# Attention maxima over 1024 columns from two double PSUM banks, and block transposes on VectorE in place of TensorE transposes

## The edit

A maximum is taken over 1024 columns, straight out of two neighbouring banks (`wide`), one such double bank for each query head, negated in the same instruction. The three parts of the maxima, in float32 and padded to four, are transposed in 32x32 blocks by VectorE (`turn_max`) between the two maxima of step 6; eight DMAs per pair instead of two bring them to `q_op`. `weigh_values` takes the columns in another order, so that VectorE's block transpose of the sums (`turn_sums`, step 1) gives the layout that the rest wants; the TensorE transposes and the three ScalarE copies per pair go. The moments of the second feed-forward part that were taken at once in a step of the last loop body are spread, one instruction group per step. At the entry of the loop two dummy matmuls of 512 columns stand after each of the last score tiles, where two of 128 columns stood.

```diff
+        wide = [ctx.enter_context(nc.psum_tensor(f"wide{n}", [P, 1024], f32)) for n in range(2)]
+        banks = [wide[n // 2][:, 512 * (n % 2):512 * (n % 2) + 512] for n in range(4)]
+        banks += [bank(f"bank{n}") for n in range(4, 8)]
         gate_b, up_b = (banks[0], banks[2]), (banks[1], banks[3])
         tr_b, y_b, q_b, k_b = banks[4], banks[5], banks[6], banks[7]
-        a_b, t_b, pv_b, misc_b = banks[0:3], banks[3:6], banks[6], banks[7]
+        t_b, pv_b = banks[4:7], banks[7]
...
-            return q % GROUP, q // GROUP
+            return GROUP - 1 - q // 2, q % 2
...
-            return GROUP - 1 - q % GROUP, q // GROUP
+            return q // 2, q % 2
...
+            def m_to_operand(K, slot):
+
+                sp.wait_ge(m_turned, at(1, K, 1))
                 for g in range(GROUP):
-                    sp.dma_start(q_op[HALF * g + MAXROW:HALF * g + MAXROW + MPARTS, slot, :].bitcast(f32)
-                                 .rearrange("a (t p) -> a t p", p=P),
-                                 m_rows[MPARTS * TILES * g:MPARTS * TILES * (g + 1), par, :]).then_inc(m_in, 16)
-
-            m_to_operand(0, 0, 0)
+                    rows = q_op[HALF * g + MAXROW:HALF * g + MAXROW + MPARTS, slot, :].bitcast(f32).rearrange(
+                        "a (t b i) -> a t b i", b=BLOCKS, i=SQ)
+                    for b in range(BLOCKS):
+                        sp.dma_start(rows[:, :, b, :], m_rows[SQ * b:SQ * b + SQ, g, :]).then_inc(m_in, 16)
...
-                wait_alone(pool, m_max, at(1, K, 1))
-                pool.tensor_scalar(m_neg[:, :, :], m16[:, par, :, :], -1.0, None, ALU.mult).then_inc(m_split, 1)
-                wait_alone(pool, m_split, at(5, K, 1))
-                pool.tensor_copy(m_parts[:, par, :, 0, :], m_neg[:, :, :]).then_inc(m_split, 1)
-                wait_alone(pool, m_split, at(5, K, 2))
-                pool.tensor_tensor(m_res[:, :, :], m_neg[:, :, :], m_parts[:, par, :, 0, :],
-                                   ALU.subtract).then_inc(m_split, 1)
-                wait_alone(pool, m_split, at(5, K, 3))
-                pool.tensor_copy(m_parts[:, par, :, 1, :], m_res[:, :, :]).then_inc(m_split, 1)
-                wait_alone(pool, m_split, at(5, K, 4))
-                pool.tensor_tensor(m_parts[:, par, :, 2, :], m_res[:, :, :], m_parts[:, par, :, 1, :],
-                                   ALU.subtract).then_inc(m_split, 1)
+                wait_alone(pool, a_used, at(2 * TILES, K, 2 * TILES))
+                if not (isinstance(K, int) and K == 0):
+                    wait_alone(pool, m_turned, at(1, K, 0))
+                pool.tensor_copy(m_hi[:, :, :], m_neg[:, par, :, :]).then_inc(m_split, 1)
+                wait_alone(pool, m_split, at(MSTEPS, K, 1))
+                pool.tensor_tensor(m_res[:, :, :], m_neg[:, par, :, :], m_hi[:, :, :], ALU.subtract).then_inc(m_split, 1)
+                pool.tensor_copy(m_parts[:, :, 0, :], m_hi[:, :, :]).then_inc(m_split, 1)
+                wait_alone(pool, m_split, at(MSTEPS, K, 3))
+                pool.tensor_copy(m_mid[:, :, :], m_res[:, :, :]).then_inc(m_split, 1)
+                wait_alone(pool, m_split, at(MSTEPS, K, 4))
+                pool.tensor_tensor(m_parts[:, :, 2, :], m_res[:, :, :], m_mid[:, :, :], ALU.subtract).then_inc(m_split, 1)
+                pool.tensor_copy(m_parts[:, :, 1, :], m_mid[:, :, :]).then_inc(m_split, 1)
...
-            def max_rows(K, par):
-                act.wait_ge(m_ps, at(1, K, 1))
-                act.activation(m_rows[:, par, :], misc_b[:, :].bitcast(bf16)[0:MCOLS, 0:P], ACT.Copy
-                               ).then_inc(m_sb, 1)
-
-            def sums_out(J, par):
-                act.wait_ge(o_ps, at(1, J, 1))
-                act.activation(o_s[:, par, :, :, :],
-                               misc_b[:, :].rearrange("p (c q e) -> p c q e", c=4, q=4)[:, :, :, 0:VW],
-                               ACT.Copy).then_inc(o_sb, 1)
-
-            def pv_out(J, par):
-                act.wait_ge(pv_done, at(1, J, 1))
-                act.activation(o_t[:, par, :], pv_b[:, :], ACT.Copy).then_inc(pv_sb, 1)
-
...
-                            if i == 2 and q == 1 and not (first and u == 0):
-                                sums_out(J - 1, (u - 1) % 2)
-                            if i == 6 and q == 1 and not (last and u == SLOTS - 1):
-                                max_rows(J + 1, (u + 1) % 2)
-                        if i == 0 and not (first and u == 0):
-                            pv_out(J - 1, (u - 1) % 2)
...
+            def ahead_moments(i, pair, h):
+
+                if i == 0:
+                    if later(pair, h, 2):
+                        dve.wait_ge(f3.xhat, at(2, pair, h - 1))
+                    dve.wait_ge(f3.src, at(2, pair, h + 1))
+                if i < TPC:
+                    step = dve.bn_stats(st6[:, h, i, :], x_n[:, h, i, :])
+                    if i == TPC - 1:
+                        step.then_inc(f3.ln, 1)
+                elif i == TPC:
+                    dve.wait_ge(f3.ln, at(4, pair, 2 * h + 1))
+                    for m in range(TPC):
+                        step = dve.bn_aggr(mv[:, h, m, :], st6[:, h, m, :])
+                    step.then_inc(f3.ln, 1)
...
-            def row_maxima(K, par, st, quarters=range(2 * GROUP)):
-
-                for q in quarters:
-                    n = 4 * st + q
-                    dve.wait_ge(a_ready, at(32, K, n + 1))
-                    g, half = other_quarter(q)
-                    dve.tensor_reduce(mx[:, par, g, st, half:half + 1], a_b[n % 3][:, :], AX.X, ALU.max
+            def row_maxima(K, par, st, heads=range(GROUP)):
+
+                for g in heads:
+                    dve.wait_ge(a_ready, at(2 * TILES, K, 2 * st + g + 1))
+                    dve.tensor_reduce(m_neg[:, par, g, st:st + 1], wide[g][:, :], AX.X, ALU.max, negate=True
                                       ).then_inc(a_used, 1)
...
+            def turn_max(K):
+
+                dve.wait_ge(m_split, at(MSTEPS, K, MSTEPS))
+                if not (isinstance(K, int) and K == 0):
+                    dve.wait_ge(m_in, at(16 * MLOADS, K, 0))
+                dve.transpose(m_rows[:, :, :].rearrange("p g i -> p (g i)"),
+                              m_parts[:, :, :, :].rearrange("p g a t -> p (g a t)")).then_inc(m_turned, 1)
+
+            def turn_sums(J, par):
+
+                dve.wait_ge(pv_done, at(1, J, 1))
+                if not (isinstance(J, int) and J < 2):
+                    dve.wait_ge(xm_added, at(1, J, -1))
+                dve.transpose(o_s[:, par, :, :, :].rearrange("p g t e -> p (g t e)"), pv_b[:, :]).then_inc(o_sb, 1)
...
-                        if not (last and u + n >= SLOTS):
-                            row_maxima(J + n, (u + n) % 2, st)
-                            if st == TILES - 1:
-                                whole_maxima(J + n, (u + n) % 2)
-                        if i == 3 and not (first and u == 0):
+                        maxima = not (last and u + n >= SLOTS)
+                        if maxima:
+                            row_maxima(J + n, (u + n) % 2, st, [0])
+                        if i == 1 and not (first and u == 0):
+                            turn_sums(J - 1, (u - 1) % 2)
+                        if i == 2 and not (first and u == 0):
                             reciprocals(J - 1, (u - 1) % 2)
-
-                        if last and i == 4 and u in AHEAD_CHUNK:
-                            ffn_moments(f3, *AHEAD_CHUNK[u])
+                        if i == 6 and not (last and u == SLOTS - 1):
+                            turn_max(J + 1)
+                        if maxima:
+                            row_maxima(J + n, (u + n) % 2, st, [1])
+
+                        if last and u in AHEAD_CHUNK:
+                            ahead_moments(i, *AHEAD_CHUNK[u])
...
+            def keep_busy(n):
+
+                for _ in range(n):
+                    mm(pv_b[:, :], ident_b[:, :], warm[:, :], start=True, stop=True)
...
-                if not (isinstance(K, int) and K == 0 and idx < 3):
-
-                    pe.wait_ge(a_used, at(32, K, (-1, 0, -2)[idx] if idx < 3 else idx - 2))
                 g, half = other_quarter(q)
+                if half == 0 and not (isinstance(K, int) and K == 0 and st == 0):
+
+                    pe.wait_ge(a_used, at(2 * TILES, K, 2 * st + g - 1))
                 rows = slice(HALF * g, HALF * g + MAXROW)
-                mm(a_b[idx % 3][:, :], q_op[rows, slot, P * st:P * st + P],
-                   k_op[rows, slot, 512 * half:512 * half + 512], start=True, stop=True).then_inc(a_ready, 1)
+                i = mm(wide[g][:, 512 * half:512 * half + 512], q_op[rows, slot, P * st:P * st + P],
+                       k_op[rows, slot, 512 * half:512 * half + 512], start=True, stop=True)
+                if half == 1:
+                    i.then_inc(a_ready, 1)
...
-                    pe.wait_ge(m_in, at(16 * GROUP, J, 16 * GROUP))
```

(197 more changed lines are left out.)

## The program it belongs to

```python
x = x + 0.5 * ffn(layernorm(x), w_gate, w_up, w_down)          # silu(gate) * up, hidden size 384
x = x + attn(layernorm(x), Wq, Wk, Wv, memory, memory_norm, memory_weight)
x = x + 0.5 * ffn(layernorm(x), w_gate, w_up, w_down)
# in attn: 16 query heads and 8 key/value heads of width 8, sequence 1024
scores = einsum('bsnd,btnd->bnst', q4, k4) * scale
probs = softmax(scores, axis=-1)
a_dot = einsum('bnst,btnd->bsnd', probs, v4)
a_mem = (elu(q) @ memory / (elu(q) @ memory_norm)[..., None])
out = a_dot * (1.0 - w) + a_mem * w
```

## Baseline

| | before |
|---|---|
| median of 3 runs (range) | 1010.07 us (1007.08 to 1010.46) |
| profiled execution, its time / its span | 1005.64 us / 1003.8 us |
| TensorE (PE) matmuls, busy share of the span | 938.7 us, 94% |
| VectorE (DVE) | 781.9 us, 78% |
| ScalarE (ACT) | 652.4 us, 65% |
| GpSimd (POOL) | 153.1 us, 15% |
| mean granted TensorE clock | 0.917 of full |
| the chain that ended last: PE / ACT | 79% / 15% |

### Its profile

One profiled execution on the slowest core, in us unless ns is written; L12 is line 12 of the kernel. 1 busy time (PEld: TensorE's weight loads), 2 busy tenths in 40 slices (PEclk: granted clock), 3 DMA queues, 4 the chain that ended last, 5 costly groups with the idle time before them and its releaser, 6 DMA issues.

```text
span 1003.8 us, 18161 instructions
## 1 busy us (share of the span) xinstructions
PE 938.7 (94%) x5212; PEld 415.8 (41%) x5212; DVE 781.9 (78%) x1476; ACT 652.4 (65%) x1347; POOL 153.1 (15%) x496
## 2 busy tenths in 40 slices
PE   7999999999999999999999999999999999998998
PEld 5566644333333333333333333333333333332565
DVE  4787786588888888898888888888888885530475
ACT  3566404477777777777777777777777765456442
POOL 6333310011111111111111111111111110111130
PEclk9999955599999999999999999999999995566999
DMA  3233310000000000000000000000000000000011
GB/s 93 75 105 104 106 32 23 23 23 23 23 23 24 24 25 28 30 25 22 22 22 22 22 23 29 31 26 22 22 22 22 22 24 1 2 1 1 22 31 33
DMA packets 24596, 31.36 MB, mean 31 GB/s; under 512 B 2800, under 2 KB 17392, under 8 KB 24560
## 3 DMA queue, kind: packets, MB, share of 16 engines
q1 hardware_dynamic: 23872, 30.32, 9.6%
q10 hardware_dynamic: 688, 0.59, 0.2%
HBM read 21.73 MB, written 8.39 MB: 30 GB/s over the span
## 4 chain that ended last, share of the span: by engine, by line
PE 79%; ACT 15%; issue 3%; DVE 2%; DMA 0%; POOL 0%; ACTq 0%; DVEq 0%
PE bank L948 28%; PE bank L936 25%; ACT probs L600 14%; PE bank L903 5%; PE bank L842 4%; PE bank L853 4%; PE bank L843 4%; PE bank L968 2%; DVE mx L741 1%; PE bank L878 1%; PE bank L867 1%; PE bank L831 1%; PE bank L868 1%; PE bank L870 1%; PE bank L957 1%
## 5 line engine op out<-in xcount | busy, mean ns | idle before, releaser
L741 DVE TENSOR_REDUCE mx<-bank 128x1 f32<-128x512 f32 x1024 | 636.2, 684 | 112.2 <-PE bank L903 108.3
L600 ACT ACTIVATE probs<-bank 128x512 f32<-128x512 f32 x1024 | 535.7, 603 | 204.2 <-PE bank L936 204.1
L936 PE MATMUL bank<-q_op,k_op 36*128 36x512 f32 x1024 | 400.8, 478 | 49.4 <-ACT probs L600 46.9
L903 PE MATMUL bank<-k_op,q_op 33*128 33x512 f32 x1024 | 405.6, 485 | 2.8 <-DVE mx L741 2.7
L936 PEld LDWEIGHTS bank<-q_op,k_op 36*128 36x128 f32 x1024 | 182.3, 199 | 360.5 <-ACT probs L600 290.8
L948 PE MATMUL bank<-probs,v 128*32 128x512 f32 x2048 | 299.4, 660 | 0.0
L903 PEld LDWEIGHTS bank<-k_op,q_op 33*128 33x128 f32 x1024 | 182.2, 199 | 14.7 <-DVE mx L741 9.6
L656 DVE SCALAR_TENSOR_TENSOR gated<-th,bank 128x512 f32<-128x512 f32 x48 | 32.7, 680 | 68.8 <-ACT th L531 68.5
L948 PEld LDWEIGHTS bank<-probs,v 128*32 128x32 f32 x2048 | 41.7, 111 | 69.1 <-ACT probs L600 67.7
L531 ACT ACTIVATE th<-bank 128x512 f32<-128x512 f32 x48 | 28.6, 595 | 44.8 <-PE bank L843 44.7
L438 POOL TENSOR_TENSOR r_mix<-r_sum,omw 128x16 f32<-128x16 f32 x32 | 7.1, 221 | 317.8 <-DVE r_sum L771 317.8
(11 more groups left out here) (85 smaller groups left out, 460.2 us busy)
## 6 DMA issues: line engine op xcount, KB each, us to landing
q_op<-q_spill SPq DMA_DIRECT2D x64, 128.0 KB
k_op<-k_spill SPq DMA_DIRECT2D x128, 64.0 KB
q_spill<-q_p SPq DMA_DIRECT2D x8, 512.0 KB, 3.7
x_n<-x SPq DMA_DIRECT2D x8, 256.0 KB, 3.0
x_r<-x SPq DMA_DIRECT2D x8, 256.0 KB, 3.3
k_spill<-k_p SPq DMA_DIRECT2D x8, 256.0 KB, 3.9
out<-out_c SPq DMA_DIRECT2D x8, 256.0 KB, 2.3
q_op<-m_rows SPq DMA_DIRECT2D x64, 12.0 KB
```

The costliest lines, as they stand in the source:

```text
L600: act.activation(probs[:, i % 2, 2 * g + half, :], t_b[(4 * i + q) % 3][:, :], ACT.Exp, scale=SM_SCALE).then_inc(p_ready, 1)
L741: dve.tensor_reduce(mx[:, par, g, st, half:half + 1], a_b[n % 3][:, :], AX.X, ALU.max).then_inc(a_used, 1)
L903: mm(a_b[idx % 3][:, :], q_op[rows, slot, P * st:P * st + P], k_op[rows, slot, 512 * half:512 * half + 512], start=True, stop=True).then_i ...
L936: mm(t_b[idx % 3][:, :], k_op[rows, u, P * i:P * i + P], q_op[rows, u, 512 * half:512 * half + 512], start=True, stop=True).then_inc(t_rea ...
```

## On the chip

The edit cost 32.8% of the run time.

| | before | after |
|---|---|---|
| median | 1009.54 us (4 runs) | 1340.49 us (1339.55 to 1340.59, 4 runs) |
| ratio, 95% interval | | 1.328 [1.326, 1.331] |
| profiled execution, time / span | 1005.64 / 1003.8 us | 1340.45 / 1338.7 us |
| mean granted TensorE clock | 0.917 | 0.577 |
| the loop: from its first scores to the first matmul behind it | 157.6 to 932.1 us | 161.5 to 1268.0 us |

The account below looks back on a forecast made before the run. The loop of 32 pairs was taken as bound by TensorE's order. Pairs of 36.4 us against 22.7 add 425 us, less some 39 for earlier slow stretches: near 1395, or 1375 with parts at the full clock; range 1080 to 1410.

Parts of the forecast that it names:

- the forecast's pair of 36.4 us: One loop pair at the lower clock: 33.6 us of steps plus about 2.8 of waiting, against 22.7 before; +425 us.
- some 20 us were taken off for parts of the loop at the full clock: In the loop: some parts would run at the full clock, bringing the time from near 1395 to 1375 us.
- The wait for the DMAs: Before each next pair: eight issues on SyncE take 6.4 us, so TensorE waits 4.7 us, about 2.8 at the lower clock.
- A wait of over 2 us in every pair should hold most of the loop at 4.2 us a step: In the loop: TensorE's repeated waits keep the clock low, making a pair's steps 33.6 us.
- the forecast's way to the other side: The eight issues overlap or land in time, transposes go, the fall at 824 us is spared: about 955 us; faster 0.17.
- the transposes that go as 25 us saved: TensorE's stream in the loop loses some 0.6 us a pair for the sums and 0.2 for the maxima.
- a short shortage: In the kernel before: TensorE busy only 1.47 of 2 us, then the clock at 0.50 for some 70 us.
- The step itself: One step of TensorE's loop cycle: 2.74 us at the full clock, 4.2 at the lower, left as it is.

## Afterwards

### Why the forecast came out, and where its reasons did not

**The main cause.** The changed kernel takes 1340.5 us instead of 1009.5 because TensorE ran nearly the whole attention loop at 0.50 of its clock, the 1.2 GHz level: a step of the loop took 4.07 us instead of 2.74. Both kernels enter the loop at 0.50. The kernel before got the full clock back at 199 us, right behind its first transposes of the sums on TensorE, and kept it up to 824 us. The change did two things to that, and each alone is shown to keep the loop slow:

- It took those transposes out. With TensorE's two new waits taken away and nothing put back, the kernel took 1285.2 us, at 0.50 through 940 us of the loop in all of which TensorE was busy. With four dummy transposes in every pair besides (products whose result nothing reads), it took 970.4 us.
- It put two waits of TensorE into every pair, which drop a clock that is up. With the waits kept and the four dummy transposes in every pair, it took 1318.9 us: the clock rose behind ten of 31 groups, and nine of the ten times it fell in the next pair's wait for the DMAs. With the waits kept and forty dummy products ahead of the loop it took 1340.4 us: the loop began at 1.00, and the first wait, of 3.45 us, ended that. With the forty products and no waits it took 932.5 us.

That the transposes lifted the clock of the kernel before is read from its timeline and from these dummies; the kernel before without its transposes was not run.

**The direction and the time held, in part by luck.** Slower was forecast, at 1375 us in a range of 1080 to 1410, mostly at 4.2 us a step. The step was 4.07 us. The terms were less good than the total: the forecast's pair of 36.4 us, with 2.8 of waiting, measured 34.9 with 2.2; some 20 us were taken off for parts of the loop at the full clock, of which there were none; and a second cause of the low clock, enough by itself, was not in the forecast at all.

**The wait for the DMAs was real, and over-sized.** The forecast took 0.80 us of SyncE for each of eight issues and 4.7 us of waiting at the full clock, 2.8 at the lower one. The issues took 0.68 us each, and TensorE waited 3.5 us and 1.2 us. That idle time itself is 34.5 us of the 331.

**A wait was overlooked.** The product with the values waits in step 1 for VectorE's transpose of the last pair's sums, 1.0 us a pair. With this wait alone kept and the loop begun at the full clock, the kernel took 1309.2 us.

**The step of the reasoning that was only half right is the cause of the low clock.** "A wait of over 2 us in every pair should hold most of the loop at 4.2 us a step": the waits would have held it there, as the runs with a lifted clock show, but it did not take them. Without any wait the loop stayed at 0.50 all the same. So the forecast's way to the other side, about 955 us if the DMAs land in time, was closed too: with no waits it took 1285.2 us. The forecast counted the transposes that go as 25 us saved. It had seen the clock fall behind a short shortage, at 822 us of the kernel before, and had not asked what made it rise at 199 us. The waits explain why a lifted clock would not have lasted, not why it was never lifted.

The Trainium skill, in "TensorE: Matmul & The Clock Gate", section "HAM oscillation — how this bites in real kernels", has TensorE slowed again by waits between bursts of matmuls. The runs agree: waits of 1.11 and 3.45 us did it. The same page of the Trainium skill, "Part 1: The HAM clock gate (the "warmup" mystery)", says that activity releases the throttle; by that the loop without waits should have got the full clock. It did not in 940 us of uninterrupted work, so here the measurement decides: being busy was not enough.

**The step itself was taken as unchanged, and was not.** At the full clock it came to 2.60 us against 2.74. In the timelines the last maxima tile of a step now starts together with the last score tile, where it started about 0.1 us later before; that this comes from the new order of the heads was not tried alone. Without the waits and with the forty products, the changed kernel is 8% faster than before (0.923 [0.913, 0.933]). Not all of this is the change's own: the kernel before is at 0.50 for some 41 and 71 us of its loop, which costs it some 39 us of the 77 (an estimate from its steps of 4.20 and 2.74 us), and it was not run with the forty products.

**What stays open:** why a group of four transposes lifts the clock at one time and not at another (without waits the third group did, with them about one in three; in the kernel before the one at 198 us did, and those at 841 and 876 us did not), and which property of a matmul counts. The bfloat16 dummies of 512 columns that the change puts between the last score tiles did not lift it (0.50 from 148 to 161 us, busy for 12.66 of 13 us); the forty products ahead of the loop did.

### What to carry to other kernels

Read the granted clock by stage ahead of any sum, and ask of each change both what may drop the clock and what had lifted it: work that looks like overhead on the busiest engine may be what lifts it. This loop held either clock by itself, so its entry and stalls as short as 1.11 us decided its time, and an edit that seems useless alone (1285 and 1319 us) has to be tried together with its partner (970 us). Count small DMAs by the issuing engine's time, 0.63 to 0.82 us each here, and place their start that far ahead of the first reader.

### What the runs showed of the hardware that was not expected

- At 0.50, a loop that kept TensorE busy for 940 of 940 us never got the full clock; the same loop, begun at 1.00, kept it for 580 us in which it was busy for 566.
- One wait of 1.11 us, in which TensorE was busy for 2.81 of 4 us, cost the full clock up to 1198 us, nearly the end of the loop. Waits of 0.75 and 0.89 us, one in each of two other runs, left it at 1.00.
- Eight DMAs of 4 KB were issued at 0.68 us each, two of 12 KB at 0.80, and one of 128 KB in 0.66 to 0.70 us: the price is one of the issue, hardly one of the bytes.
- VectorE's block transpose of 128x512 float32 out of PSUM took 0.71 us, and a maximum over 1024 columns 1.21 us where two over 512 took 1.37.
